# A decoder layer: first score maxima ahead of the token statistics, and key and query parts written to DRAM once

## The edit

The token statistics that followed group 0 are made group by group: those of group 1 inside step 0, after the first maximum; those of groups 2 and 3 together at the end of step 4. The normalizations of groups 2 and 3 stand at the ends of steps 6 and 8. The DRAM copies of keys and queries hold each part once; they are written by one transfer in place of three, and read by three transfers of 24 rows in place of one of 72.

```diff
-KROWS = PARTS * PARTS * XH
+SIDE = PARTS * XH
+KROWS = PARTS * SIDE
...
+NORM_STEP = (None, 1, 6, 8)
...
-        k_rows = dram("k_rows", [NG, PARTS, PARTS, XH * H, GP], BF16)
-        q_rows = dram("q_rows", [NG, PARTS, PARTS, XH * H, GP], BF16)
+        k_rows = dram("k_rows", [NG, PARTS, XH * H, GP], BF16)
+        q_rows = dram("q_rows", [NG, PARTS, XH * H, GP], BF16)
...
             def keys_out(g):
 
                 sp.wait_ge(s["kt_done"], g + 1)
-                for i in range(PARTS):
-                    sp.dma_start(k_rows[g, i].rearrange("j r k -> r j k"), KT[:, g % 2, :, :]).then_inc(k_out[g], 16)
+                sp.dma_start(k_rows[g].rearrange("j r k -> r j k"), KT[:, g % 2, :, :]).then_inc(k_out[g], 16)
 
             def keys_in(g):
...
-                sp.dma_start(KP[0:KROWS, g % 2, :, :],
-                             k_rows[g].rearrange("i j (d h) k -> (i j d) h k", h=H)).then_inc(k_in[g], 16)
+                for i in range(PARTS):
+                    sp.dma_start(KP[i * SIDE:(i + 1) * SIDE, g % 2, :, :],
+                                 k_rows[g].rearrange("j (d h) k -> (j d) h k", h=H)).then_inc(k_in[g], 16)
...
             def queries(g):
 
                 sp.wait_ge(s["qt_done"], g + 1)
-                for j in range(PARTS):
-                    sp.dma_start(q_rows[g].rearrange("i j r q -> j r i q")[j], QT[:, :, :]).then_inc(q_out[g], 16)
+                sp.dma_start(q_rows[g].rearrange("i r q -> r i q"), QT[:, :, :]).then_inc(q_out[g], 16)
 
             def queries_in(g):
...
-                sp.dma_start(QP[0:KROWS, g % 2, :, :],
-                             q_rows[g].rearrange("i j (d h) q -> (i j d) h q", h=H)).then_inc(q_in[g], 16)
+                for i in range(PARTS):
+                    sp.dma_start(QP[i * SIDE:(i + 1) * SIDE, g % 2, :, :],
+                                 q_rows[g, i, None].rearrange("a (d h) q -> a d h q", h=H).broadcast_to([PARTS, XH, H, GP])).then_inc(q_in[g], 16)
...
                 if n == 0:
...
-                    token_rstd(1, slice(GB, B))
+                    token_rstd(1, slice(GB, 2 * GB))
+                if n == 5:
+                    token_rstd(2, slice(2 * GB, B))
...
             def token_norm(grp):
 
-                dve.wait_ge(s["rstd_x"], min(grp, 1) + 1)
+                dve.wait_ge(s["rstd_x"], min(grp, 2) + 1)
...
             keys_full(0)
-            token_stats(1, range(GB, B))
...
+                if n == 0:
+                    token_stats(1, range(GB, 2 * GB))
                 xs = scores(n)
...
                 for grp in range(1, NG):
-                    if grp == n:
+                    if NORM_STEP[grp] == n:
                         token_norm(grp)
...
                     v.reciprocal(RCP[:, n % 4, :], SUM[:, n % 4, :]).then_inc(s["sum_recip"], 1)
+                if n == 4:
+                    token_stats(2, range(2 * GB, B))
```

More of the change, by code:

```diff
@@ L381, in keys_out @@
                 sp.wait_ge(s["kt_done"], g + 1)
-                for i in range(PARTS):
-                    sp.dma_start(k_rows[g, i].rearrange("j r k -> r j k"), KT[:, g % 2, :, :]).then_inc(k_out[g], 16)
+                sp.dma_start(k_rows[g].rearrange("j r k -> r j k"), KT[:, g % 2, :, :]).then_inc(k_out[g], 16)
             def keys_in(g):
-                sp.wait_ge(k_out[g], 16 * PARTS)
+                sp.wait_ge(k_out[g], 16)
                 if g >= 2:
                     sp.wait_ge(s["st_full"], UG * (g - 1))
-                sp.dma_start(KP[0:KROWS, g % 2, :, :],
-                             k_rows[g].rearrange("i j (d h) k -> (i j d) h k", h=H)).then_inc(k_in[g], 16)
+                for i in range(PARTS):
+                    sp.dma_start(KP[i * SIDE:(i + 1) * SIDE, g % 2, :, :],
+                                 k_rows[g].rearrange("j (d h) k -> (j d) h k", h=H)).then_inc(k_in[g], 16)
                 for half in range(GB):
@@ L398, in queries @@
                 sp.wait_ge(s["qt_done"], g + 1)
-                for j in range(PARTS):
-                    sp.dma_start(q_rows[g].rearrange("i j r q -> j r i q")[j], QT[:, :, :]).then_inc(q_out[g], 16)
+                sp.dma_start(q_rows[g].rearrange("i r q -> r i q"), QT[:, :, :]).then_inc(q_out[g], 16)
             def queries_in(g):
-                sp.wait_ge(q_out[g], 16 * PARTS)
+                sp.wait_ge(q_out[g], 16)
                 if g >= 2:
                     sp.wait_ge(s["st_full"], UG * (g - 1))
-                sp.dma_start(QP[0:KROWS, g % 2, :, :],
-                             q_rows[g].rearrange("i j (d h) q -> (i j d) h q", h=H)).then_inc(q_in[g], 16)
+                for i in range(PARTS):
+                    sp.dma_start(QP[i * SIDE:(i + 1) * SIDE, g % 2, :, :],
+                                 q_rows[g, i, None].rearrange("a (d h) q -> a d h q", h=H).broadcast_to([PARTS, XH, H, GP])).then_inc(q_in[g], 16)
             for w in range(RAW):
@@ L670, in _ @@
                         if i >= 2:
-                            act.wait_ge(k_out[i - 2], 16 * PARTS)
+                            act.wait_ge(k_out[i - 2], 16)
                         a.activation(KT[:, i % 2, 0, :], shared("kt", i)[:, 0:GP], ACT.Copy).then_inc(s["kh_done"], 1)
@@ L740, in _ @@
                         if m == 0:
-                            act.wait_ge(k_out[NG - 1], 16 * PARTS)
+                            act.wait_ge(k_out[NG - 1], 16)
                         a.activation(EH[:, m % 4, :], shared("st", m)[:, :], ACT.Exp).then_inc(s["eh_done"], 1)
@@ L747, in _ @@
                         if i:
-                            act.wait_ge(q_out[i - 1], 16 * PARTS)
+                            act.wait_ge(q_out[i - 1], 16)
                         a.activation(QT[:, 0, :], shared("qt", i)[:, 0:GP], ACT.Copy,
@@ L781, in token_stats @@
             def token_stats(i, bs):
-                dve.wait_ge(x_in_sem[i], 16)
+                dve.wait_ge(x_in_sem[min(i, 1)], 16)
                 for b in bs:
@@ L1203, in cross_scores @@
                 if x % UG == 0:
-                    pe.wait_ge(k_in[grp], 16 * (1 + GB))
-                    pe.wait_ge(q_in[grp], 16)
+                    pe.wait_ge(k_in[grp], 16 * (PARTS + GB))
+                    pe.wait_ge(q_in[grp], 16 * PARTS)
                 for j in range(HU):
```

## The computation

```python
def _L0_attn_ref(latents, ln_gamma, ln_beta, Wq, Wk, Wv, Wo):
    ...
    x = (latents - mu) * jax.lax.rsqrt(var + 1e-05) * ln_gamma + ln_beta
    q = (x @ Wq).reshape(b, s, HEADS, DIM_HEAD).transpose(0, 2, 1, 3)
    ...
    scores = jnp.einsum('bhqd,bhkd->bhqk', q * scale, k * scale)
    weights = jax.nn.softmax(scores.astype(jnp.float32), axis=-1).astype(scores.dtype)
    out = jnp.einsum('bhqk,bhkd->bhqd', weights, v)
    ...
def _L0_xattn_ref(memory, query, b, seq_len):
    ...
    k_mem, v_mem = jnp.split(memory, 2, axis=2)
    Q = _split_heads(query, NUM_HEADS) * dh ** (-0.5)
    ...
    logits = jnp.einsum('bhqd,bhkd->bhqk', Q, Kh) + b
    ...
x = _layernorm(x + _L0_attn_ref(x, ...), axis=-1)
x = _layernorm(x + _L0_xattn_ref(ctx_2048, x, ...), axis=-1)
x = _layernorm(x + _L0_ffn_ref(x, ...), axis=-1)
```

## Where the time went without the edit

| | us |
|---|---|
| median of 2 runs | 265.02 (264.13 to 265.92) |
| the profiled execution: time | 261.25 |
| the profiled execution: span | 259.4 |
| PE busy | 229.4 (88%) |
| PE weight loads busy | 210.9 (81%) |
| DVE busy | 195.5 (75%) |
| ACT busy | 154.1 (59%) |
| POOL busy | 144.4 (56%) |
| mean granted TensorE clock | 0.985 |

### Its profile

One profiled execution on the slowest core, in us unless ns is written; L12 is line 12 of the kernel. 1 busy time (PEld: TensorE's weight loads), 2 busy tenths in 40 slices (PEclk: granted clock), 3 DMA queues, 4 the chain that ended last, 5 costly groups with the idle time before them and its releaser, 6 DMA issues.

```text
span 259.4 us, 6678 instructions
## 1 busy us (share of the span) xinstructions
PE 229.4 (88%) x2384; PEld 210.9 (81%) x2384; DVE 195.5 (75%) x476; ACT 154.1 (59%) x507; POOL 144.4 (56%) x211
## 2 busy tenths in 40 slices
PE   7749989999999999999778995999979798999991
PEld 7738879998888878898667995998968797989981
DVE  2477867879778795787975899674999679777863
ACT  3466774868666459784777643396734696534450
POOL 2554984354823168755579353769837477742432
PEclk9997999999999999999999999799999999999999
DMA  5990032289590005203024030150000000000000
GB/s 123 298 283 27 3 93 76 41 203 224 143 309 15 1 4 139 48 13 85 4 72 115 5 96 0 44 145 3 4 1 1 25 2 3 3 20 1 3 20 20
DMA packets 25272, 17.61 MB, mean 68 GB/s; under 512 B 4302, under 2 KB 24280, under 8 KB 24664
## 3 DMA queue, kind: packets, MB, share of 16 engines
q1 hardware_dynamic: 23480, 16.66, 24.2%
q10 hardware_dynamic: 1760, 0.53, 1.2%
HBM read 11.69 MB, written 5.25 MB: 65 GB/s over the span
## 4 chain that ended last, share of the span: by engine, by line
PE 43%; DVE 24%; DMA 9%; issue 7%; POOL 7%; ACT 5%; SPq 4%; POOLq 0%; DVEq 0%; ACTq 0%
PE bank L1318 8%; PE bank L1080 7%; PE bank L1081 6%; PE bank L1082 6%; PE bank L1086 4%; DVE NMX L884 4%; DMA X<-in_x 4%; DVE SG L932 3%; DMA GUD<-in_L_ffn_up_w 3%; PE bank L1124 3%; PE bank L1163 3%; PE bank L1150 2%; POOL EX L555 2%; ACT EX L707 2%; DMA QP<-MXT 2%
## 5 line engine op out<-in xcount | busy, mean ns | idle before, releaser
L707 ACT ACTIVATE EX<-bank,NMX 128x128 f32<-128x128 f32 x128 | 45.7, 368 | 29.9 <-DVE NMX L891 29.5
L555 POOL TENSOR_TENSOR EX<-EX,RCP 128x512 f32<-128x512 f32 x32 | 33.2, 1040 | 39.2 <-DVE RCP L1007 38.8
L1318 PE MATMUL bank<-WD,HT 128*128 128x128 f32 x256 | 36.0, 284 | 2.4 <-DVE MR L965 1.0
L1318 PEld LDWEIGHTS bank<-WD,HT 128*128 128x128 f32 x256 | 32.0, 196 | 3.2 <-DVE HT L952 1.9
L687 ACT ACTIVATE SG<-bank 128x512 f32<-128x512 f32 x32 | 19.2, 601 | 25.3 <-PE bank L1082 25.3
L959 DVE COPY PTs<-bank 128x512 f32<-128x512 f32 x32 | 22.1, 690 | 14.5 <-PE bank L1086 14.1
L932 DVE SCALAR_TENSOR_TENSOR SG<-SG,bank 128x512 f32<-128x512 f32 x32 | 21.8, 681 | 11.6 <-ACT SG L687 11.6
L564 POOL TENSOR_TENSOR Z<-WY,Z 128x256 f32<-128x256 f32 x27 | 19.8, 732 | 14.9 <-ACT WY L700 14.8
L707 ACT ACTIVATION_READ_ACCUMULATOR EX<-bank,NMX 128x1 f32 x128 | 26.3, 205 | 0.0
L742 ACT ACTIVATE EH<-bank 128x512 f16<-128x512 f32 x32 | 18.9, 591 | 11.8 <-PE bank L1282 9.8
L884 DVE TENSOR_REDUCE NMX<-bank 128x4 f32<-128x512 f32 x32 | 21.5, 673 | 5.0 <-PE bank L1208 5.0
(11 more groups left out here) (173 smaller groups left out, 699.0 us busy)
## 6 DMA issues: line engine op xcount, KB each, us to landing
k_rows<-KT SPq DMA_DIRECT2D x12, 192.0 KB, 4.1
KP<-k_rows SPq DMA_DIRECT2D x4, 576.0 KB
q_rows<-QT SPq DMA_DIRECT2D x12, 192.0 KB, 2.4
QP<-q_rows SPq DMA_DIRECT2D x4, 576.0 KB
GUD<-in_L_ffn_gate_w SPq DMA_DIRECT2D x4, 256.0 KB, 6.5
GUD<-in_L_ffn_up_w SPq DMA_DIRECT2D x4, 256.0 KB, 7.0
GUD<-in_L_ffn_down_w SPq DMA_DIRECT2D x4, 256.0 KB, 5.2
WV<-in_L_attn_Wv SPq DMA_DIRECT2D x1, 512.0 KB, 8.1
```

Of the source, the lines that this page charges most:

```text
L555: g.tensor_tensor(e, e, RCP[:, n % 4, :, None].broadcast_to([P, HU, P]), ALU.mult).then_inc(s["p_norm"], 1)
L707: ins = a.activation(EX[:, n % 3, j * P:(j + 1) * P], bank[S_BANK[n % 3]][:, j * P:(j + 1) * P], ACT.Exp, bias=NMX[:, n % 4, j:j + 1], acc ...
L1318: ins = mm(to[:, h2 * D:(h2 + 1) * D], HT[:, f % 2, i, h2 * P:(h2 + 1) * P], WD[:, e, i, :], start=i == 0, stop=i == 1)
```

## A guess before measuring

At the start the kernel waits on VectorE, later on GpSimd for some ten microseconds. 2.2 + 0.6 - 0.5 + 0.7 = 3.0 us, perhaps 0.5 more from the clock: 265.0 - 3.5 = 261.5 us; 8 chances in 10 for 259.0 to 264.0.

## Timing with the edit

The kernel now needs 6.0% more time.

| | before | after |
|---|---|---|
| median, us | 264.07 (261.42 to 265.92, 10 runs) | 279.75 (277.17 to 280.75, 11 runs) |
| ratio | | 1.0598, 95% interval 1.0547 to 1.0649 |
| the profiled execution: time, us | 261.25 | 277.31 |
| the profiled execution: span, us | 259.4 | 275.5 |

A forecast was written before the change was run, and what follows sets the result against it.

The forecast's parts named there:

- an earlier start: Start of the kernel: with the maximum first, it starts at about 12.3 us, not 14.52, so the first step comes 2.2 us sooner.
- a small price for the moved statistics: Step 4, normalizations in steps 6 and 8: about 1.4 us of VectorE returns, mostly hidden; 0.5 us subtracted.
- a small gain from lighter transfers: Key and query transfers: a third of the written bytes, one write issue for three; 0.7 of TensorE's 1.0 us wait returns.
- the normalization that leaves step 2: Steps 2 and 3: two 0.59 us normalizations leave, one just ahead of the reciprocal GpSimd waited 3.00 us for; 0.6 us gained.
- the guess on the clock: TensorE, less idle at 14 to 20 us, perhaps keeps its higher clock, for perhaps 0.5 us more.
- The way named as the strongest to the other side: Step 4 and late normalizations delay maxima, 1.4 + 1.2 us; three read issues delay expert weights a microsecond; about 265.5 us.

## Looking back

### Why the prediction was wrong

The forecast was 261.5 us in place of 265.0 us. It summed an earlier start, a small price for the moved statistics, and a small gain from lighter transfers. The result was slower by 6%. The step that failed, with the wrong sign and by a size that outweighs all others, is the transfers.

The main cause: the new query read names the three repeated copies as the outermost dimension of its source, and the chip carried this transfer on 3 of its 16 DMA engines. With these query transfers alone, all else as before, the kernel took 282.56 us against 264.15 us, 18.4 us more, and the DMA share during the read was 0.19 to 0.20. With the full change and only the rows' order turned in the query and key reads, so that 8 features and not 3 copies are outermost, the share was 0.49 to 0.54 and the time 259.9 us against 279.75 us. Bytes, number of transfers and repeated reading were the same in both. The profile does not name the engines by number; that it is three of them is read from 3/16 = 0.19, from the change to 8/16 = 0.5, and from the packets under way at once: three for 97% of the time from 109 to 113 us in the kernel after, eight for 90% of the time from 101 to 103 us with the rows turned. The early maximum and the statistics alone gained 3.2 us, and 18.4 - 3.2 = 15.2 us is near the measured loss of 279.75 - 264.07 = 15.7 us.

The page "DMA: Bandwidth & Descriptors" of the Trainium skill states, under "Why a DMA increments its semaphore by 16 and not by 1", that a copy is divided over k engines, where k is the largest number up to 16 that divides the sizes of both sides' slowest dimensions, those of size 1 passed over. The trace agrees: by it the changed read would have 3 engines (0.19, measured 0.19 to 0.20), the turned one 8 (0.50, measured 0.49 to 0.54), and 72 rows in one transfer 12 (0.75, measured up to 0.71). Its section "Rules for kernel authors" names a leading broadcast of c copies as a way to at most c engines, which is this case.

How 576 KB on few engines became 16 us, by the traces of before and after:
- The read of the first group's queries took 10.02 us (with the rows turned 5.69 us), and TensorE stood 5.1 us for it.
- For the later groups TensorE did not stand for the query rows, but the small transfers of the maxima, issued behind them, took 7.6, 7.5 and 5.4 us, and TensorE stood 4.2, 2.1 and 1.1 us for them, 7.4 us in all.
- TensorE's other wait on transfers, for expert weights, grew from 0.4 to 1.7 us. That is not the query read's doing: with the statistics alone it was 1.5 us, and with the query transfers alone the trace has no such wait.
- During or right after TensorE's waits of 5.1, 4.2 and 2.1 us the granted clock fell to the lower level, 1.2 GHz; after the fourth, of 1.1 us, it stayed at 1.00. 16 score matmuls that take 1.16 us at 2.4 GHz took 2.08 us after the wait that ended at 115.86 us. TensorE's busy time grew by 6.2 us with the same instructions, and its mean granted clock fell from 0.985 to 0.953.

The sum is 6.2 us more busy and 9.9 us more idle, 16.1 us in the span. Idle grew less than the waits on transfers (14.2 against 1.0 us): 0.7 us of that is less idle time up to the first query write (7.8 in place of 8.5 us), and the rest is not followed up.

The other steps, point by point:
- The first step was to come 2.2 us sooner, with 0.6 us more from the normalization that leaves step 2. The mechanism was right: the first maximum starts at 12.29 us in place of 14.52, and the first query write 2.85 us sooner. Its size is less sure, as part of the 2.85 us is a higher clock: in the kernel with the turned rows, where the granted clock from 12.3 to 27 us was 0.88 as before, the first query write came 65.64 - 63.80 = 1.84 us sooner.
- The statistics in step 4 were to cost about 0.5 us, and perhaps 0.5 us was to come back from the clock. The early maximum and the statistics alone gave 3.2 us (260.93 against 264.15 us), against 2.3 us counted without the clock and 2.8 us with it. That the number is near is in part luck: much of the 3.2 us goes with the granted clock, 0.976 to 0.983 in these runs against 0.962 to 0.977 before, and at 0.976 and 0.977 the two kernels were 1.2 us apart (260.76 and 261.93 us). From 12.3 to 27 us the mean granted clock rose from 0.88 to 1.00 in the kernel after, but was 0.88 again with the turned rows, so the guess on the clock held in some kernels and not in all.
- A third of the written bytes and fewer write issues were to give 0.7 us. This is the term that failed: the query transfers alone cost 18.4 us. The prediction looked at how many bytes and issues there are and at how long TensorE waited for them until now; it did not ask on how many engines the new access pattern would be carried. The keys alone, read in three transfers without a repeated dimension, did no harm: with only the query transfers put back as before, the changed kernel took 259.88 us.
- The way named as the strongest to the other side, statistics and read issues that hold up the steps, was not it either. The three read issues do take longer on the queue (2.20 us in place of 0.33 us), and they are still there in the kernel with the turned rows, at 259.9 us.

### What to carry to other kernels

When a transfer is rewritten to move fewer bytes, look at its outermost dimension before counting bytes: a repeated dimension of 3 put outermost in the source made the read of 576 KB take 10 us, and with 8 outermost the same bytes left the kernel at 259.9 us. A low DMA share in a stretch in which everything waits for a transfer (0.19 here) was the sign that few engines carried it, and small transfers issued behind it waited too. Where waits were short before (1.0 us in all), a change there has little to gain, but can lose far more.

### What the runs showed of the hardware that was not expected

- A transfer with a source of 3 x 8 rows was carried at about 75 to 82 GB/s, with 8 x 3 rows at 141 to 170 GB/s in stretches of 2 us. In the first case three 8 KB packets were under way at once, in the second eight, and with 72 rows in one transfer twelve (87% of the time from 139 to 141 us in the kernel before).
- In the kernel after, the 4 KB transfers issued behind such a read took up to 7.6 us, where the median of all of their kind is 2.2 us.
- A wait of TensorE was paid a second time by the clock: after 4.15 us of waiting the granted clock was 0.84 in the stretch of 115 to 117 us and 0.50 in the next 2 us.
